# Expert tiles of a mixture-of-experts layer: whole tiles first, the experts' remainders in seven last tiles of 112 down to 16 rows

## What was changed

The tiles of 128 rows hold only the experts' whole tiles. What is left of each expert, under 128 rows, is ranked by size, and the remainders take a tile each in falling order behind the whole tiles. Any set of counts then fits into 16 tiles of 128 rows and seven of at most 112, 96, 80, 64, 48, 32 and 16 rows; every operation of the loop works on the rows of its tile. The slot arithmetic on VectorE gets a rank of the remainders and a second term for their slots (`slot_of` has twice the elements), and four operations on 128 x 184 elements stand between the first part of `token_row` and `tile_expert`. The number of tiles stays 23, and so do the copies of w1, the number of matmuls and the number of gathers and scatters.

```diff
     LAG = 2
     EARLY_EXPERTS = 5
     FULL = N // P
-    BIG = float(1 << 30)
+    BIG = float(3 << 29)
     ds = bass.ds
+
+    def rows_of(t):
+        return P if t < FULL else P - (t - FULL + 1) * (P // E)
+
+    assert N % P == 0 and P % E == 0 and SLOT_TILES == FULL + E - 1
     assert D == P and NH == 2 and E == 8 and 2 * S == 32 and SLOT_TILES % 2 == 1
 
     with ExitStack() as ctx:
...
                     pool.wait_ge(f["token_row_ready"], 2)
                 if t >= XS_RING:
                     pool.wait_ge(f["ys_ready"], t - XS_RING + 1)
-                nc.gpsimd.indirect_dma_start(xs_sb[:, t % XS_RING, :], None, token_rows,
-                                             bass.IndirectOffsetOnAxis(ap=token_row[:, t:t + 1], axis=0)
+                n = rows_of(t)
+                nc.gpsimd.indirect_dma_start(xs_sb[0:n, t % XS_RING, :], None, token_rows,
+                                             bass.IndirectOffsetOnAxis(ap=token_row[0:n, t:t + 1], axis=0)
                                              ).then_inc(f["xs_loaded"][t % XS_RING], 16)
 
             def scatter(t):
                 pool.wait_ge(f["ys_ready"], t + 1)
-                nc.gpsimd.indirect_dma_start(into, bass.IndirectOffsetOnAxis(ap=token_row[:, t:t + 1], axis=0),
-                                             ys_sb[:, t % YS_RING, :], None).then_inc(f["ys_stored"][t % YS_RING], 16)
+                n = rows_of(t)
+                nc.gpsimd.indirect_dma_start(into, bass.IndirectOffsetOnAxis(ap=token_row[0:n, t:t + 1], axis=0),
+                                             ys_sb[0:n, t % YS_RING, :], None).then_inc(f["ys_stored"][t % YS_RING], 16)
 
             pool.wait_ge(f["row_stored"], 16 * NG)
             pool.wait_ge(f["token_row_ready"], 1)
...
             chain(dve, nc.vector.tensor_tensor_scan(upto_tile[:], scan_keep[:].rearrange("p e j -> p (e j)"),
                                                     of_tile, 0.0, ALU.mult, ALU.add))
             counts = upto_tile[:].rearrange("p (e j) -> p e j", e=E)[:, :, NT - 1]
-            chain(dve, nc.vector.tensor_scalar(expert_rows[:], counts, (P - 1) / 2.0, BIG, ALU.add, ALU.add))
-            nc.vector.tensor_tensor(upto_tile[:], upto_tile[:], before_less_tile, ALU.add)
-            chain(dve, nc.vector.tensor_tensor_scan(past_row[:], expert_rows[:], minus_big[:], 0.0, ALU.add, ALU.add))
-            chain(dve, nc.vector.scalar_tensor_tensor(out=minus_first[:], in0=expert_rows[:], scalar=-BIG,
-                                                      in1=past_row[:], op0=ALU.add, op1=ALU.subtract))
-            chain(dve, nc.vector.tensor_tensor(slot_of[:], upto_tile[:].rearrange("p (e j) -> p e j", e=E),
-                                               minus_first[:].unsqueeze(2).broadcast_to([P, E, NT]), ALU.subtract))
-            chain(dve, nc.vector.tensor_tensor(slot_of[:], slot_of[:], chosen[:], ALU.mult))
+            per_expert = [P, E, NT]
+            to_pair = [P, E, E]
+            place, lift = slot_of[:, 0], slot_of[:, 1]
+
+            nc.vector.tensor_tensor(counts_less[:], counts, expert_eighth[:, 0, :], ALU.subtract)
+            chain(dve, nc.vector.tensor_scalar(expert_rows[:], counts, -(P - 1) / 2.0, BIG, ALU.add, ALU.add))
+            nc.vector.tensor_scalar(whole_rows[:], expert_rows[:], -BIG, None, ALU.add)
+            nc.vector.tensor_tensor(place.rearrange("p e j -> p (e j)"), upto_tile[:], before_less_tile, ALU.add)
+            nc.vector.tensor_tensor_scan(past_row[:], expert_rows[:], minus_big[:], 0.0, ALU.add, ALU.add)
+
+            chain(dve, nc.vector.scalar_tensor_tensor(out=rest_key[:], in0=expert_rows[:], scalar=-BIG,
+                                                      in1=counts_less[:], op0=ALU.add, op1=ALU.subtract))
+            nc.vector.tensor_tensor(in_rest[:], place, whole_rows[:].unsqueeze(2).broadcast_to(per_expert), ALU.is_ge)
+            nc.vector.tensor_tensor(minus_first[:], whole_rows[:], past_row[:], ALU.subtract)
+            nc.vector.tensor_scalar(rest_base[:], past_row[:], past_row[:, E - 1:E], -1.0, ALU.subtract, ALU.mult)
+            chain(dve, nc.vector.tensor_tensor(smaller_key[:], rest_key[:].unsqueeze(1).broadcast_to(to_pair),
+                                               rest_key[:].unsqueeze(2).broadcast_to(to_pair), ALU.is_lt))
+            nc.vector.tensor_tensor(in_rest[:], in_rest[:], chosen[:], ALU.mult)
+            nc.vector.tensor_tensor(place, place, minus_first[:].unsqueeze(2).broadcast_to(per_expert), ALU.subtract)
+            chain(dve, nc.vector.tensor_reduce(rest_rank[:], smaller_key[:], AX.X, ALU.add))
+            nc.vector.tensor_tensor(place, place, chosen[:], ALU.mult)
+            chain(dve, nc.vector.scalar_tensor_tensor(out=rest_step[:], in0=rest_rank[:], scalar=float(P),
+                                                      in1=rest_base[:], op0=ALU.mult, op1=ALU.add))
+            chain(dve, nc.vector.tensor_tensor(lift, in_rest[:], rest_step[:].unsqueeze(2).broadcast_to(per_expert),
+                                               ALU.mult))
             with nc.allow_low_precision(reason="a slot is a whole number below 4096"):
-                chain(dve, nc.vector.tensor_reduce(slot[:], slot_of[:].rearrange("p e j -> p j e"), AX.X, ALU.add))
+                chain(dve, nc.vector.tensor_reduce(slot[:], slot_of[:].rearrange("p a e j -> p j (a e)"), AX.X, ALU.add))
             nc.vector.tensor_scalar(slot_parts_i[:, 0, :], slot[:], LOG_P, None, ALU.arith_shift_right)
             chain(dve, nc.vector.tensor_scalar(slot_parts_i[:, 1, :], slot[:], P - 1, None, ALU.bitwise_and))
             chain(dve, nc.vector.tensor_copy(slot_parts[:], slot_parts_i[:]))
...
                                         ALU.is_equal).then_inc(f["at_lane_ready"], 1)
             first, rest = slice(0, FULL), slice(FULL, SLOT_TILES)
             again = slice(0, SLOT_TILES - FULL)
-            past = past_row[:].unsqueeze(1).broadcast_to([P, SLOT_TILES, E])
-            chain(dve, nc.vector.tensor_tensor(tile_past[:], past,
-                                               tile_base[:].unsqueeze(2).broadcast_to([P, SLOT_TILES, E]), ALU.is_le))
-            chain(dve, nc.vector.tensor_reduce(tile_expert_f[:], tile_past[:], AX.X, ALU.add))
+            per_tile = [P, SLOT_TILES, E]
+            base_of_tile = tile_base[:].unsqueeze(2).broadcast_to(per_tile)
+            nc.vector.tensor_tensor(tile_past[:], past_row[:].unsqueeze(1).broadcast_to(per_tile), base_of_tile, ALU.is_le)
+            nc.vector.tensor_tensor(rest_base[:], rest_step[:], past_row[:], ALU.add)
+            chain(dve, nc.vector.scalar_tensor_tensor(out=rest_weight[:], in0=rest_key[:], scalar=0.0,
+                                                      in1=expert_less[:], op0=ALU.is_lt, op1=ALU.mult))
             dve.wait_ge(f["info_psum"], 1)
             own = psum[:, 7, 0:2 * SLOT_TILES].rearrange("p (a t) -> p a t", a=2)
             head = psum[:, 6, 0:2 * SLOT_TILES].rearrange("p (a t) -> p a t", a=2)
...
                                     ).then_inc(f["token_row_ready"], 1)
             nc.vector.tensor_tensor(all_row[:], own_row[:], lent_row[:], ALU.add)
 
+            chain(dve, nc.vector.tensor_tensor(tile_rest[:], rest_base[:].unsqueeze(1).broadcast_to(per_tile),
+                                               base_of_tile, ALU.is_equal))
+            chain(dve, nc.vector.tensor_tensor(tile_rest[:], tile_rest[:],
+                                               rest_weight[:].unsqueeze(1).broadcast_to(per_tile), ALU.mult))
+            chain(dve, nc.vector.tensor_tensor(tile_past[:], tile_past[:], tile_rest[:], ALU.add))
+            chain(dve, nc.vector.tensor_reduce(tile_expert_f[:], tile_past[:], AX.X, ALU.add))
             nc.vector.tensor_copy(tile_expert[:, first], tile_expert_f[:, first])
             nc.vector.tensor_scalar(beyond[:], tile_expert_f[:, rest], float(E), None, ALU.is_equal)
             chain(dve, nc.vector.tensor_scalar(stand_in[:], tile_expert_f[:, again], -float(E), None, ALU.add))
...
 
             def gate(t):
 
-                k = t % 2
+                k, width = t % 2, FC * rows_of(t)
                 dve.wait_ge(f["gate_ready"], t + 1)
                 dve.wait_ge(f["h_g"], t + 1)
                 if t >= U_RING:
                     dve.wait_ge(f["ys_psum"], t - U_RING + 1)
-                nc.vector.tensor_tensor(u_sb[:, t % U_RING, :], gate_sb[:, k, :], psum[:, 2 * k + 1, :],
-                                        ALU.mult).then_inc(f["u_ready"], 1)
+                nc.vector.tensor_tensor(u_sb[:, t % U_RING, 0:width], gate_sb[:, k, 0:width],
+                                        psum[:, 2 * k + 1, 0:width], ALU.mult).then_inc(f["u_ready"], 1)
 
             def give(t):
 
...
                 dve.wait_ge(f["xs_loaded"][t % XS_RING], f["xs_before"][t % XS_RING] + 16 * (t // XS_RING + 1))
                 if t >= YS_RING:
```

(45 more changed lines are left out.)

## The computation

```python
def _L0_ffn_ref(hidden_states, router_w, router_b, w1, w2):   # w1 (8, 128, 1024), w2 (8, 512, 128)
    b, s, d = hidden_states.shape
    x = hidden_states.reshape(-1, d)
    route = jax.nn.softmax(x @ router_w + router_b, axis=1)
    max_prob = jnp.max(route, axis=1, keepdims=True)
    max_ind = jnp.argmax(route, axis=1)
    out = jnp.zeros_like(x)
    for e in range(8):
        a, g = jnp.split(x @ w1[e], 2, axis=1)
        y = jax.nn.silu(a) * g @ w2[e]
        out = jnp.where((max_ind == e)[:, None], y, out)
    return (out * max_prob).reshape(b, s, d)
x = x + 0.5 * _L0_ffn_ref(_layernorm(x, axis=-1), router_w, router_b, w1, w2)
x = x + _L0_attn_ref(_layernorm(x, axis=-1), ...)             # the state-space layer
x = x + 0.5 * _L0_ffn_ref(_layernorm(x, axis=-1), router_w, router_b, w1, w2)
```

## The kernel as it stood

| | |
|---|---|
| median of 3 runs | 424.14 us (423.93 to 426.44) |
| the profiled execution: its own time, its span | 423.22 us, 421.5 us |
| granted TensorE clock, mean over the span | 0.976 of full |
| busy: PE, DVE, ACT, POOL | 91%, 74%, 62%, 62% |
| w1 copy, one tile, DVE (L487) | 692 ns |
| silu(a) * g, one tile, DVE (L496) | 684 ns |
| silu, one tile, ACT (L565) | 594 ns |
| a gather and a scatter on POOL (L373, L379) | 1020 and 1094 ns |
| first layer: chosen (L410) starts, first token_row (L466) ends, first gather starts | 14.56, 22.69, 24.33 us |
| second layer: first token_row (L466) ends, tile_expert (L477) ends, first gather starts | 339.31, 340.19, 340.15 us |
| second layer: first w1 copy (L487) starts, first w1 matmul (L667) starts | 340.95, 344.19 us |
| second layer: last scatter of the chain (L379) starts | 415.17 us |

### One profiled run, no edit

One profiled execution on the slowest core, in us unless ns is written; L12 is line 12 of the kernel. 1 busy time (PEld: TensorE's weight loads), 2 busy tenths in 40 slices (PEclk: granted clock), 3 DMA queues, 4 the chain that ended last, 5 costly groups with the idle time before them and its releaser, 6 DMA issues.

```text
span 421.5 us, 8666 instructions
## 1 busy us (share of the span) xinstructions
PE 384.4 (91%) x3068; PEld 351.4 (83%) x3068; DVE 309.8 (74%) x475; ACT 262.3 (62%) x508; POOL 260.6 (62%) x190
## 2 busy tenths in 40 slices
PE   8979999995898988999999899999998989999894
PEld 8979989895764477899998789999898978998894
DVE  3835544562799699999999999999969845545361
ACT  3324423340397999999999999999545325334230
POOL 7054667653001009999999999999950054666643
PEclk9889999999799999999999999999999899999998
DMA  7928592111300266543453445434237411121210
GB/s 206 341 57 257 152 387 67 38 33 34 99 0 5 44 153 20 169 141 126 145 163 131 126 143 164 131 128 156 82 103 297 104 34 33 39 48 38 53 33 25
DMA packets 42731, 47.48 MB, mean 113 GB/s; under 512 B 13313, under 2 KB 34370, under 8 KB 42178
## 3 DMA queue, kind: packets, MB, share of 16 engines
q1 hardware_dynamic: 37634, 39.72, 30.9%
q0 software_dynamic: 2944, 6.13, 6.1%
q10 hardware_dynamic: 2112, 1.08, 1.1%
HBM read 37.38 MB, written 9.54 MB: 111 GB/s over the span
## 4 chain that ended last, share of the span: by engine, by line
PE 39%; ACT 28%; DVE 16%; DMA 6%; POOL 4%; issue 4%; POOLq 0%; SPq 0%; ACTq 0%; DVEq 0%
PE psum L667 20%; ACT phase L1057 12%; ACT phase L1067 10%; PE psum L679 10%; DVE phase L973 8%; POOL w_sb L892 4%; DVE xc L1294 4%; DMA token_rows<-x_tok 2%; PE psum L1190 2%; PE psum L603 2%; PE psum L655 2%; PE psum L335 2%; DMA phase<-token_rows,token_row 1%; DMA x_tok<-x_rows 1%; DMA x_tok<-attn_x 1%
## 5 line engine op out<-in xcount | busy, mean ns | idle before, releaser
L892 POOL TENSOR_TENSOR w_sb<-phase,w_sb 128x1024 f32<-128x1024 f32 x62 | 144.7, 2446 | 0.0
L973 DVE TENSOR_TENSOR_SCAN phase<-phase,psum 128x1024 f32<-128x1024 f32 x64 | 142.1, 2271 | 3.0 <-PE psum L1140 2.2
L667 PE MATMUL psum<-phase 128*128 128x128 f32 x736 | 92.9, 279 | 3.3 <-issue 2.2
L667 PEld LDWEIGHTS psum<-phase 128*128 128x128 f32 x736 | 87.9, 194 | 4.1 <-issue 2.5
L373 POOL DMA_INDIRECT phase<-token_rows,token_row x46 | 46.9, 1020 | 55.1 <-DVE token_row L475 26.3
L1057 ACT ACTIVATE phase<-dtxT,B_cols 128x256 f32<-128x256 f32 x192 | 80.6, 517 | 0.2
L1158 PE MATMUL psum<-ident,w_sb 128*128 128x128 f32 x512 | 67.5, 276 | 3.3 <-DVE silu_z L966 0.9
L1067 ACT ACTIVATE phase<-dt,neg_A 128x1024 f32<-128x1024 f32 x64 | 70.4, 1159 | 0.0
L496 DVE TENSOR_TENSOR phase<-phase,psum 128x512 f32<-128x512 f32 x46 | 31.5, 684 | 47.7 <-PE psum L667 28.9
L1158 PEld LDWEIGHTS psum<-ident,w_sb 128*128 128x128 f32 x512 | 56.5, 141 | 8.6 <-POOL w_sb L892 6.9
L565 ACT ACTIVATE phase<-psum 128x512 f32<-128x512 f32 x46 | 27.3, 594 | 48.7 <-remote 24.0
(11 more groups left out here) (180 smaller groups left out, 399.9 us busy)
## 6 DMA issues: line engine op xcount, KB each, us to landing
w_sb<-c_rows SPq DMA_DIRECT2D x32, 512.0 KB, 3.9
w_sb<-ffn_w SPq DMA_DIRECT2D x16, 512.0 KB, 8.1
B_diag<-dt SPq DMA_DIRECT2D x4, 1024.0 KB
phase<-B_diag SPq DMA_DIRECT2D x32, 128.0 KB, 3.8
w_sb<-ffn_w SPq DMA_DIRECT2D x8, 256.0 KB, 8.0
token_rows<-x_tok SPq DMA_DIRECT2D x4, 264.0 KB, 5.2
token_rows<-x_tok ACTq DMA_DIRECT2D x4, 264.0 KB, 6.2
x_tok<-attn_x SPq DMA_DIRECT2D x4, 256.0 KB, 4.1
```

What stands on the lines that cost most here:

```text
L667: last = nc.tensor.matmul(psum[:, 2 * k + part, c * P:(c + 1) * P], w1_tile[:, t % W1_RING, part * F + c * P:part * F + (c + 1) * P], xsT_ ...
L892: nc.gpsimd.tensor_tensor(hC[:, k % HC_RING, :], H[:, k % H_RING, :], C_sb[:, j % C_RING, :], ALU.mult).then_inc(M["hC_ready"], 1)
L973: nc.vector.tensor_tensor_scan(H[:, k % H_RING, :], dA[:, k % DECAY_RING, :], dBx_bank[k % SLOTS], 0.0, ALU.mult, ALU.add).then_inc(M["sca ...
```

## Timing with the edit

The kernel now needs 0.91% more time.

The change made the kernel slightly slower: 427.24 us, the median of 33 runs (423.74 to 443.19), against 423.63 us for the kernel before (33 runs). The ratio is 1.0091, with a 95% interval of 1.0070 to 1.0112, so 3.9 us (3.0 to 4.7) more. The ratio leaves out executions over 1.5% above a kernel's fastest, on both sides; the two medians as they stand are 3.6 us apart.

What follows compares the result with a forecast made beforehand. TensorE was taken to bound both expert loops, the 23 tiles costing what they did before. 424.1 + 1.6 + 0.3 + 0.5 - 1.4 = 425.1 us, between 421.5 and 427.8 us.

Steps and rivals of the forecast that it cites:

- The second layer's front: Slot arithmetic ahead of the second layer's loop: longer operations come to about 1.6 us, all on the path, +1.6 us.
- The first layer's front: Ahead of the first layer's loop: the row store frees the gathers 1.35 us after token_row, so only about +0.3 us shows.
- The four operations ahead of the tiles' experts: Before tile_expert: about 1.4 us, mostly hidden behind the first gather; +0.5 us allowed for them and a lower clock together.
- The allowance of 0.5 us for the clock: +0.5 us for a lower clock after TensorE's longer wait, together with the four operations before tile_expert.
- The w1 passes do not follow the columns: Expert loops: a w1 pass with fewer moving columns still loads 128x128, so it stays near 112 ns.
- the strongest way to a faster kernel: Expert loops: pass time follows columns, about 413 us, or 420 if only w2 shrinks; faster by over 1%: 0.17.
- The w2 passes and transposes: Expert loops: w2 passes load fewer columns but still move 128, taken as unchanged at 0.89 us a tile; transposes not mentioned.
- The saving of 0.7 us at each loop's end: Last tile of 16 rows: gating, residual, scatter and the 2.75 us DMA shrink, perhaps -0.7 us, twice.

## Looking back

### Why the prediction was right within its range, and where its steps missed

The forecast was 425.1 us, 1.0 us above the 424.1 us of the kernel before, with a range of 421.5 to 427.8 us. Measured were 427.24 us, 3.9 us above the kernel before. The direction and the bound (TensorE, whose time in the loop does not follow the rows) held, but the extra cost was four times the forecast, and that the median lies in the range is partly luck: the kernel before measured 423.6 us in the same runs and not 424.1, and 3.9 us on top of 424.1 would have been 428.0. The costs of the clock and of the narrow passes and transposes were sized too low or at nothing, the first layer's stretch ahead of the loop a little too low, and one saving did not come.

**The main cause is the longer slot arithmetic on VectorE ahead of each loop.** The stretch from the choice of the experts to the first w1 matmul is called the front here. With every tile at 128 rows and the new arithmetic kept the kernel still took 428.6 us against 425.7 us (ratio 1.0063, 1.0028 to 1.0098). With the old order of the tiles restored as well, so that the arithmetic alone was longer, it took 431.1 us (ratio 1.0106, 1.0055 to 1.0157). With full tiles and TensorE kept busy during the arithmetic it took 3.0 us more than the kernel before (ratio 1.0071, 1.0045 to 1.0097), and in that kernel's trace the first w1 matmul stood 0.8 us and 1.9 us later behind the choice of the expert than before (14.71 against 13.91 us, 15.32 against 13.45 us), 2.7 us in all; 0.2 us of it lie ahead of the arithmetic.

**The second layer's front** was forecast at +1.6 us. VectorE's part measured +1.54 us (6.54 to 8.08 us from the first scan to the token list), and from that scan to the first w1 matmul it was 13.0 us instead of 11.4 us where the clock stayed full. Right.

**The first layer's front** was forecast at +0.3 us, since the gathers waited for the stored rows 1.35 us longer than for the token list. There the arithmetic grew by 1.2 us (6.89 to 8.10 us), and the first w1 matmul came 0.6 us later in both profiles of the change. In these the token list ended the gathers' wait; with TensorE's wait filled it was the stored rows again, and the matmul came 0.5 us later all the same. Right in kind, 0.3 us too small.

**The four operations ahead of the tiles' experts** were forecast to hide mostly behind the first gather. They do: from the token list to the first w1 matmul the kernel before took 4.88 us and the change, at full clock, 4.95 us.

**The allowance of 0.5 us for the clock was too small in some executions, and this is the first step that missed.** TensorE's filler is 14 matmuls long and then waits for VectorE. That wait grew from 0.49 to 2.33 us in the second layer. In one profile the granted clock was full (2.4 GHz) in the 2 us of the wait, then 0.70 and 0.50 (1.2 GHz) in the next two windows; the tile-list matmuls took 1.43 us instead of 0.99, the filler 5.56 us instead of 4.71, and the first w1 matmul came 17.2 us after the choice. With 8 more filler matmuls the idle stretch was 0.56 us, the clock stayed at 2.4 GHz and the first w1 matmul came at 15.3 us. The fall is not certain: of six profiles with a wait of 2.33 to 2.37 us (two of the change, four of its variants) it fell in three, one of them the change, and stayed full in three, one of them the change too. In the three where it fell it had come back from 0.50 less than 4 us before the wait; in the others it had been full for over 8 us. The Trainium skill, in TensorE: Matmul & The Clock Gate, What's actually happening, has the throttled state as the default that activity releases. The traces agree in part: in the profile above the fall to 0.50 stands behind the idle stretch and is gone when it is filled, and in the other profile of the same kernel the same stretch had no fall behind it.

**How much of the time is the clock** can be estimated from the mean granted clock of each timed run. A straight line through the runs that the ratios use, with one slope for all kernels timed on one chip, gives 1.8 to 2.8 us for each 0.01 of mean clock. At equal clock it leaves the change 3.8 us (2.0 to 5.5) above the kernel before on the chip where it measured 6.9 us, and 3.7 us (2.7 to 4.6) with the wait filled. With all tiles full it leaves 1.8 us (0.9 to 2.7), with the arithmetic alone longer 3.0 us (1.7 to 4.3), with all tiles full and the wait filled 2.6 us (1.6 to 3.5), and with narrow tiles but full transposes 1.8 us (0.7 to 2.9). By this estimate what the filler gained between the two chips is the clock's alone, the arithmetic costs about the length of the two fronts, and the rest is the narrow passes. It rests on few runs, and it takes the clock to act alike in all these kernels.

**The w1 passes do not follow the columns**: right, and it is what kept the strongest way to a faster kernel from coming. With transposes of full width, 16 passes took 1.76 us for 96 columns, 1.73 us for 64 and 1.72 us for 48, against 1.79 us for 128, while each still loads 128x128 weights. The forecast took this from router matmuls of 8 columns at 122 ns a pass. The seven last tiles have half the rows and almost all of the time.

**The w2 passes and transposes were taken as unchanged, and this step failed.** In the change w2 took 1.00 to 1.09 us on a narrow tile where 0.89 us was usual, and a tile was spaced 2.93 to 3.04 us instead of 2.79 us. This starts behind the transpose that reads 64 rows (w2 1.09 us) and not behind the one of 80 rows (0.93 us). With full transposes and everything else narrow the spacing fell to 2.70 to 2.81 us. At the loop's end, where the w2 passes on loads of 64 and fewer columns alternate with w1 passes, full w2 loads on top of the full transposes brought the run from the last transpose to the last residual from 9.13 to 8.71 us; most of that is in the w1 passes between (1.00 to 0.82 us for 8 passes), little in the w2 passes themselves (1.02 to 0.97 us). In the traces the narrow tiles cost about 0.9 us a loop (0.65 us in the last four spacings, 0.22 us behind them). The times do not resolve it: restoring both forms gave the lowest ratio (1.0029, 0.9993 to 1.0065), but part of that is a higher mean clock, and full tiles with the wait filled were 0.15% faster than narrow ones with overlapping intervals. The Trainium skill, in TensorE: Matmul & The Clock Gate, LDWEIGHTS (loading the stationary operand), says that a weight load goes by its columns and not by its rows. On the single load the trace agrees: a transpose's load of 16x128 took 0.13 us and one of 128x128 0.14 us; the price is paid by its neighbours.

**The saving of 0.7 us at each loop's end did not come, and this step failed too.** The last tile's gating, residual and scatter work on 16 rows, but the last transpose to the last residual took 9.22 us against 9.00 us, since the slower w2 and w1 passes of the last tiles lie in it, and from there to the end of the span 5.5 us against 5.4 us: the last scatter and the run to the end don't follow the rows. With those passes restored 0.28 us were saved (8.71 against 8.99 us with all tiles full), so this term was sized more than twice too large even for its own mechanism.

In sum the forecast had +1.6 and +0.3 us for the fronts, +0.5 for the clock and -1.4 for the ends. The traces have about +1.6 and +0.6 for the fronts at full clock, between 0 and +2 for the clock in the second front alone, and +0.9 a loop for narrow passes, 0.22 us of it at the loop's end, where the forecast had the saving. These are single executions, and pauses of TensorE at other places move a loop by as much.

What stays open: the exact split of the 3.9 us between arithmetic, narrow passes and clock, and why the form with full transposes and w2 loads had a mean clock of 0.975 without any more filler while other forms with the same wait had 0.967 to 0.970. Running the new arithmetic twice moved the first w1 matmuls 3.6 and 2.6 us later but the median only 2.3 us (435.2 against 432.9 us) and the ratio by 0.8 us, with intervals that overlap, so that the end follows the fronts one for one was not confirmed.

### What to carry to other kernels

Halving the rows of a tile pays only if the engine that bounds the loop takes its time by rows: look for a matmul of the same stationary size and fewer moving columns in the trace, and if its passes are as long, leave the tiles full. Arithmetic put on the serial stretch ahead of a loop is paid each time, and a filler sized for the old wait leaves TensorE idle for longer, so that the clock can fall behind it. Where rows are padded anyway, try transposes and weight loads at full size even if only part of the result is used: here full transposes alone brought the spacing of the last four tiles from about 2.95 to 2.74 us. And compare the mean clock of the runs before small differences of time are put down to an edit.

### What the runs showed of the hardware that was not expected

Counted from start to start, a transpose of 64 or fewer input rows (and as many moving columns) between full matmuls lengthened its own slot from 0.11 us to between 0.16 and 0.21 us, the 16 w1 passes ahead of it by about 0.1 us (1.85 us for 96 columns against 1.76 us with a full transpose) and the w2 passes behind it by about 0.1 us; behind one of 80 rows the w2 passes took 0.93 us. Whether it is the rows or the columns was not separated.

Where 8 w1 passes on 16 columns stood between w2 passes, w2 weight loads of 64 and fewer columns made the w1 passes take 1.00 us, and full w2 loads 0.82 us; the w2 passes took 1.02 and 0.97 us. What inside TensorE does this was not tried.

The idle stretch of 2.33 to 2.37 us in the second layer's front was followed by a clock of 0.50 in some profiles and by a full clock in others, for the same kernel.
